# Head norm with one weight product on VectorE, typed strips of one product per head, and new lane orders

### What does this kernel compute?

```python
def _L2_gnn_ref(nodes_embed, node_adj, W, a_src, a_dst, bias, ln_gamma, ln_beta):
    h = jnp.einsum('bnd,hde->bhne', nodes_embed, W)
    e_src = jnp.einsum('bhne,hte->bhtn', h, a_src)
    e_dst = jnp.einsum('bhne,hte->bhtn', h, a_dst)
    weight = 0
    for t in range(5):
        mask = (node_adj == t + 1).astype(h.dtype)[:, None]
        weight = weight + mask * (e_src[:, :, t, :, None] + e_dst[:, :, t, None, :])
    weight = jax.nn.leaky_relu(weight, negative_slope=0.01)
    weight = jnp.where(node_adj[:, None] == 0, -1e9, weight)
    attention = jax.nn.softmax(weight, axis=-1)
    dst = jnp.einsum('bhij,bhje->bhie', attention, h) + bias[None, :, None, :]
    out = jax.nn.relu(dst) + h
    mu, var = out.mean(axis=-1, keepdims=True), out.var(axis=-1, keepdims=True)
    out = (out - mu) / jnp.sqrt(var + 1e-6) * ln_gamma[None, :, None, :] + ln_beta[None, :, None, :]
    return out.transpose(0, 2, 1, 3).reshape(b, n, hh * e)
```

### Which lines change?

The transposed strip now stands twice, on partitions 0 to 63 and 64 to 127. Its high half is written to all 128 rows, and the low half over the second 64. A selector column with two ones per head then adds high and low in one product of 128 rows, where two products of 32 rows stood. The weight row times reciprocal deviation is formed by GpSimd into the buffer `vp`, and VectorE multiplies once where it multiplied twice. A few small tiles share memory. All five lane orders are other strings (the same number of steps for each engine). The fallback for other edge types, which VectorE enters when the count of such edges asks for it, adds its two halves with one copy more.

```diff
-        unit, one_row = sb("unit", [P, 2]), sb("one_row", [P, 2, P], F32R)
+        one_row = sb("one_row", [P, H2, P], F32R)
...
-        lr_half = [[h[:, half, 0:N] for half in (0, 1)] for h in qk]
+        lr_halves = [h[:, 0, 0:N] for h in qk]
...
+        gain = vp
...
# GpSimd, types_mean
                     nc.gpsimd.tensor_tensor(hrs[l][:], hvar[l][:], power[:], ALU.pow).then_inc(sem(l, "C", "hln_rstd"), 1)
+                    pool.wait_ge(sem(l, "C", "hln_rstd"), nth("C", "hln_rstd", at, 1))
+                    pool.wait_ge(sem(l, "C", "o2_ready"), nth("C", "o2_ready", at, 1))
+                    nc.gpsimd.tensor_tensor(by_head(gain[l]), rowt("l2_g").rearrange("p t (h d) -> p t h d", h=H2),
+                                            hrs[l][:, :, None].rearrange("p (t h) e -> p t h e", t=NT).broadcast_to([P, NT, H2, HO]), ALU.mult)\
+                        .then_inc(sem(l, "C", "hln_rstd"), 1)
...
# TensorE, strips
                     for h in range(H2):
-                        strip = slice(HD * (h % 2), HD * (h % 2 + 1))
-                        for half in (0, 1):
-                            m = mm(b[h % 2][:, h // 2, :], one_row[strip, h // 2, :], lr_half[l][half][strip, :], half == 0, half == 1)
-                        m.then_inc(sem(l, "C", "s_psum"), 1)
+                        mm(b[h % 2][:, h // 2, :], one_row[:, h, :], lr_halves[l], True, True).then_inc(sem(l, "C", "s_psum"), 1)
...
# VectorE, start
-            for u in range(2):
-                V.tensor_copy(one_row[:, u, :], unit[:, u:u + 1].broadcast_to([P, P])).then_inc(ones_set, 1)
+            for h in range(H2):
+                V.tensor_copy(one_row[:, h, :], unit[:, h:h + 1].broadcast_to([P, P])).then_inc(ones_set, 1)
...
# VectorE, h2 and rows
-                    V.tensor_copy(ends[l][:, t, :].rearrange("p (r c) -> p r c", c=HD)[:, 0:2, 0:4 * TYPES],
-                                  b[t][:, 1, 0:EC].rearrange("p (r c) -> p r c", r=2)).then_inc(sem(l, "C", "ends_ready"), 1)
+                    V.tensor_copy(ends[l][:, t, :].rearrange("p (w r c) -> p w r c", w=2, c=HD)[:, :, :, 0:4 * TYPES],
+                                  b[t][:, 1, 0:EC].rearrange("p (w r c) -> p w r c", w=1, r=2).broadcast_to([P, 2, 2, 4 * TYPES]))\
+                        .then_inc(sem(l, "C", "ends_ready"), 1)
...
-                    V.tensor_tensor(lr_half[l][1], b[1][:, 0, :], lr_half[l][0].bitcast(F32), ALU.subtract).then_inc(sem(l, "C", "lr_low"), 1)
+                    V.tensor_tensor(lr_halves[l][2 * HD:], b[1][2 * HD:, 0, :], lr_halves[l][2 * HD:].bitcast(F32), ALU.subtract).then_inc(sem(l, "C", "lr_low"), 1)
...
# VectorE, types_gain and types_end
-                    dve.wait_ge(sem(l, "C", "o2_gain"), nth("C", "o2_gain", at, 1))
-                    V.tensor_tensor(o2[l][:], o2[l][:], rowt("l2_g"), ALU.mult).then_inc(sem(l, "C", "o2_gain"), 1)
                 if what == "types_end":
+                    dve.wait_ge(sem(l, "C", "o2_gain"), nth("C", "o2_gain", at, 1))
+                    dve.wait_ge(sem(l, "C", "hln_rstd"), nth("C", "hln_rstd", at, 2))
+                    V.tensor_tensor(o2[l][:], o2[l][:], gain[l][:], ALU.mult).then_inc(sem(l, "C", "o2_gain"), 1)
                     dve.wait_ge(sem(l, "C", "o2_gain"), nth("C", "o2_gain", at, 2))
-                    dve.wait_ge(sem(l, "C", "hln_rstd"), nth("C", "hln_rstd", at, 1))
-                    V.tensor_tensor(by_head(o2[l]), by_head(o2[l]), hrs[l][:, :, None].rearrange("p (t h) e -> p t h e", t=NT).broadcast_to([P, NT, H2, HO]),
-                                    ALU.mult).then_inc(sem(l, "C", "o2_gain"), 1)
-                    dve.wait_ge(sem(l, "C", "o2_gain"), nth("C", "o2_gain", at, 3))
...
# the orders: other strings for all five engines; the first line of one of them
 ORDER = {
-    "vector": ("000001121100101012001010311321122020323131123232121130320233031223120112121210012012212210212112121120121111103012312212"
+    "vector": ("000001010121120011001010311321022231332011232031231211223303012231201312120210211100212212221211110122121111131220221102"
```

More of the change, by code:

```diff
@@ L38 @@
 EVEN = 0.25 * N * N
-OTHERS = 1 + 8 + TYPES * (1 + H2 * 3) + (TYPES - 1) * H2 + 1
+OTHERS = 2 + 8 + TYPES * (1 + H2 * 3) + (TYPES - 1) * H2 + 1
 ROWS = ["bv", "bo0", "ln1_g", "ln1_b", "b2", "ln2_g", "ln2_b", "l1_bias", "l2_g", "l2_b", "bo3"]
@@ L94 @@
 ORDER = {
[L95 to L107, removed]
@@ L108 @@
-    "vector": ("000001121100101012001010311321122020323131123232121130320233031223120112121210012012212210212112121120121111103012312212"
[L109 to L113, removed]
+    "sync": ("1201323013012230"),
@@ new lines @@
+    "gpsimd": ("001221210103131320221111131222221021113002302021220333311003331121333001012121123111320202223020033221113300233322332300"
+        "0020303303000013"),
+    "scalar": ("000101011100101000201122333121101223302111130102023111102212213312222002000022122011322122212231332101133101102333211111"
+        "111111313130232313320221212121222231122111321211121133211311102112020221112121322123132022122101211102302111221130220303"
+        "201110113133331333330332223020100032210200113322330322333302320103333012302120023203333302030222022002110000130013301222"
+        "112111003013031301101102323302330310000333213300020033331233200300200103322323222220212212200310332022323232330222200333"
+        "32232332230321300303222230120020000030001002113133301011301300333300133300033101001101100333313003000030"),
@@ new lines @@
+    "tensor": ("000010110110100210013212302132132131021131201120321102311202122300320120021221012212111212222212111012321310101231332203"
+        "121021311131230323323202101110123213112313121211213213101313113120222021002113211321321032021322101212301301211223123210"
+        "312111313013323322312020120011023113331231012303230303231032230103232013023302330213212002021020130010013320212223220320"
+        "210301013012303223032001233013301023003302332033002301002130313332330232322212000300330332002232323230232002302013220320"
+        "02032023322310020100021012333311030300330130130310313010303131001013030103030030"),
@@ new lines @@
+    "vector": ("000001010121120011001010311321022231332011232031231211223303012231201312120210211100212212221211110122121111131220221102"
+        "312312111311223112223102112013203211212122323121131132131002012101001013313220122123213230323321201221132102311001013212"
+        "310231103230231130123000123010132332333013132121032212313222133311023033012020330310230211331113130002203010033231202320"
+        "031131102102032311203132023122011211203012310312020202230233003200322100333220200223133010123021310213310332203232203320"
+        "203302331330232021301232323323002300230203223023203330332020003002130201202000320303001130332003013310030303330030100303"
+        "102131300033010010331030"),
@@ L130 @@
           "rinv": 1, "pv_done": 2, "ctxT_ready": 1, "c2_ready": 2, "c2_psum": 1, "o2_ready": 1,
-          "hln_step": 8 + 8 + 1, "hln_rstd": 1, "o2_gain": 3, "xc_ready": 1},
+          "hln_step": 8 + 8 + 1, "hln_rstd": 2, "o2_gain": 2, "xc_ready": 1},
     "D": {"mask_again": 1, **LN, "x_bias": 1, "q_high": 1, "q_low": 1, "k_high": 1, "k_low": 1, **HEADS_OF_8, "out_ready": 1, "out_stored": 16},
@@ L207, in build @@
         st, mv = each("st", [P, NT, 6]), each("mv", [P, NT, 2])
-        var, rstd = each("var", [P, NT]), each("rstd", [P, NT])
+        small = each("small", [P, 8])
+        var, rstd, beyond_col = ([a[:, c:d] for a in small] for c, d in ((0, NT), (NT, 2 * NT), (2 * NT, 2 * NT + 1)))
         hst, hmv = each("hst", [P, 8, 6]), each("hmv", [P, 8, 2])
@@ L211, in build @@
         deg = each("deg", [P, 3, NT])
-        beyond_col, beyond_flag = each("beyond_col", [P, 1]), each("beyond_flag", [P, 1], I32)
+        beyond_flag = each("beyond_flag", [P, 1], I32)
+        unit = hst[0][:, 0, 0:H2]
         adjn = [a[:].bitcast(F32) for a in adjr]
@@ L501, in _ @@
                     act.wait_ge(sem(l, "C", "lr_psum"), nth("C", "lr_psum", at, 1))
-                    nc.scalar.activation(lr_half[l][0], b[1][:, 0, :], ACT.Copy).then_inc(sem(l, "C", "lr_ready"), 1)
+                    nc.scalar.activation(lr_halves[l], b[1][:, 0, :], ACT.Copy).then_inc(sem(l, "C", "lr_ready"), 1)
                 if what == "h2":
@@ L538, in _ @@
                     pe.wait_ge(bias_wide, KT)
-                    pe.wait_ge(ones_set, LANES + 4)
+                    pe.wait_ge(ones_set, LANES + 2 * H2)
                     for d in range(KT):
@@ L737, in _ @@
             dve.wait_ge(eye_ready, 2)
-            for u in range(2):
[L739 to L742, removed]
-                V.tensor_copy(one_row[:, u, :], unit[:, u:u + 1].broadcast_to([P, P])).then_inc(ones_set, 1)
+            for h in range(H2):
+                c = HD * (h % 2) + 2 * TYPES * (h // 2)
+                V.tensor_reduce(unit[:, h:h + 1], ident[:].rearrange("p (a d) -> p a d", d=2 * HD)[:, :, c:c + 1], AX.XY, ALU.add).then_inc(ones_set, 1)
```

(18 more changed lines are left out.)

### What does the profiler show before the change?

One profiled execution on the slowest core, in us unless ns is written; L12 is line 12 of the kernel. 1 busy time (PEld: TensorE's weight loads), 2 busy tenths in 40 slices (PEclk: granted clock), 3 DMA queues, 4 the chain that ended last, 5 costly groups with the idle time before them and its releaser, 6 DMA issues.

```text
span 535.9 us, 11813 instructions; the slowest of 8 cores (534.5 to 535.9 us)
## 1 busy us (share of the span) xinstructions
PE 495.7 (93%) x4170; PEld 413.8 (77%) x4170; DVE 437.8 (82%) x1643; ACT 367.5 (69%) x1086; POOL 163.8 (31%) x155
## 2 busy tenths in 40 slices
PE   2989999999999999998999999999999997969897
PEld 1978888978787889765988878987798986648765
DVE  5698854799987899898999777799976999899653
ACT  3399972447659436999529985679855249984994
POOL 1172050831324422411544212072533431045000
PEclk9999999999999999999999999999999999998999
DMA  8940000000000020001000011000000000000002
GB/s 219 306 137 1 2 1 2 1 2 2 1 23 0 1 61 1 2 2 39 22 1 1 2 61 41 2 1 1 2 2 0 2 1 3 1 1 2 2 1 78
DMA packets 10657, 13.83 MB, mean 26 GB/s; under 512 B 992, under 2 KB 9312, under 8 KB 10592
## 3 DMA queue, kind: packets, MB, share of 16 engines
q1 hardware_dynamic: 10592, 13.03, 8.0%
HBM read 10.93 MB, written 2.10 MB: 24 GB/s over the span
## 4 chain that ended last, share of the span: by engine, by line
PE 52%; ACT 22%; DVE 21%; issue 3%; DMA 1%; POOL 0%; DVEq 0%; SPq 0%; ACTq 0%
PE bank L511 42%; ACT pr L474 11%; PE bank L610 6%; ACT pT L481 6%; DVE pr L841 3%; PE bank L552 2%; DVE st L779 2%; DVE pT L860 1%; DMA pT<-wqkv 1%; ACT pr L469 1%; DVE z L802 1%; PE bank L634 1%; DVE pr L906 1%; DVE qk L833 1%; DVE hst L983 1%
## 5 line engine op out<-in xcount | busy, mean ns | idle before, releaser
L474 ACT ACTIVATE pr<-pr,nmax 128x256 f32<-128x256 f32 x320 | 160.0, 510 | 9.2 <-DVE nmax L841 6.6
L358 POOL TENSOR_TENSOR rstd<-var,power 128x2 f32<-128x2 f32 x48 | 35.2, 735 | 247.3 <-DVE var L784 246.9
L841 DVE CUSTOM_DVE_ANT_0 pr<-bank,mask 128x256 f32<-128x256 f32 x256 | 94.7, 418 | 16.8 <-PE bank L511 16.7
L481 ACT ACTIVATE pT<-bank 128x512 f32<-128x512 f32 x160 | 92.0, 597 | 16.4 <-PE bank L610 15.9
L610 PE MATMUL bank<-ident,pr 128*128 128x128 f32 x640 | 91.6, 277 | 8.5 <-DVE nmax L841 4.4
L610 PEld LDWEIGHTS bank<-ident,pr 128*128 128x128 f32 x640 | 71.4, 141 | 21.9 <-issue 9.9
L511 PE MATMUL bank<-qk 32*128 32x256 f32 x768 | 59.5, 293 | 5.7 <-DVE qk L833 2.4
L474 ACT ACTIVATION_READ_ACCUMULATOR pr<-pr,nmax 128x1 f32 x320 | 64.7, 202 | 0.0
L511 PEld LDWEIGHTS bank<-qk 32*128 32x128 f32 x768 | 48.5, 184 | 17.2 <-issue 4.0
L511 PE MATMUL bank<-w_s,pr 128*128 128x256 f32 x256 | 60.3, 382 | 0.0
L451 ACT ACTIVATE qk<-bank 128x512 fp32r<-128x512 f32 x32 | 19.1, 597 | 55.8 <-PE bank L552 55.6
(11 more groups left out here) (147 smaller groups left out, 1103.7 us busy)
## 6 DMA issues: line engine op xcount, KB each, us to landing
x<-x SPq DMA_DIRECT2D x8, 256.0 KB, 3.1
adji<-adj SPq DMA_DIRECT2D x8, 256.0 KB, 6.0
out<-x SPq DMA_DIRECT2D x8, 256.0 KB, 2.1
pT<-w SPq DMA_DIRECT2D x1, 1024.0 KB, 12.6
w_s<-w SPq DMA_DIRECT2D x1, 1024.0 KB, 11.2
pT<-wqkv SPq DMA_DIRECT2D x1, 768.0 KB, 7.2
rows_s<-rows SPq DMA_DIRECT2D x1, 768.0 KB, 10.0
pr<-wqkv SPq DMA_DIRECT2D x1, 768.0 KB, 12.6
```

The lines of the kernel that those rows point to most:

```text
L358: nc.gpsimd.tensor_tensor(rstd[l][:], var[l][:], power[:, 0:NT], ALU.pow).then_inc(sem(l, s, "ln_rstd"), 1)
L474: nc.scalar.activation(pr[l][:, h % GROUP, t, :], pr[l][:, h % GROUP, t, :], ACT.Exp, scale=-1.0, bias=nmax[l][:, h, t:t + 1], accum_out=r ...
L481: nc.scalar.activation(pT[l][:, h % GROUP], b[h % 2][:], ACT.Copy).then_inc(sem(l, s, "pT_ready"), 1)
L841: V.tensor_tensor_reduce(pr[l][:, h % GROUP, t, :], b[h % 2][:, t, :], mask[l][:, t, :], -QSCALE, HUGE, ALU.add, ALU.min, nmax[l][:, h, t: ...
```

### What were the times without the change?

| | |
|---|---|
| median of 3 runs | 540.4 us |
| the profiled execution: own time, span of its slowest core | 538.03 us, 535.9 us |
| spans of the 8 cores | 534.5 to 535.9 us |
| TensorE (PE) busy in the first, second and last 67 us | 53.87, 65.18, 54.60 us |
| VectorE (DVE) busy in the same stretches | 53.33, 47.03, 45.38 us |
| granted TensorE clock, mean of the 8 cores | 0.994 to 0.997 |

### What was predicted before the run?

TensorE was taken to bound the kernel, busy for 93% of the span. VectorE's 1.3 us and up to 1 us of TensorE, less about 1 us for start and end latency, left 1.2 us: 539.2 us, range 535.0 to 543.3.

### What happened to the run time?

Change in run time: -0.37%.

| | before | after |
|---|---|---|
| median, 18 runs each in the same series | 539.85 us (538.59 to 541.11) | 537.5 us (536.66 to 539.22) |
| ratio, 95% interval | | 0.9963 [0.9953, 0.9973] |
| profiled execution: own time, span of its slowest core | 538.03, 535.9 us | 536.74, 534.8 us |
| granted TensorE clock, by core | 0.994 to 0.997 | 0.984 to 0.994 |

A forecast was written before the change was run, and what follows sets the result against it.

The forecast's parts named there:

- TensorE gives 1 us by the strips: Strips: four full-height products take about 0.61 us where eight narrow ones took 0.73; 0.12 us a graph, 1 us in all.
- VectorE wins 7 us, less 0.6 us for the wider copies: Head norm: products of 865 and 692 ns become one of about 692 ns, 0.87 us a graph; wider copies take back 0.6.
- About a fifth of what VectorE saves comes off the kernel: Sum: of 6 us of VectorE work saved, about a fifth lies on the chain (21%), which gives 1.3 us.
- The chain from the power to the new x grows by 1.1 us a graph: Head norm: from the power's end, 1.56 us becomes 2.66 us; four lanes mostly cover it, the last graphs may show it.
- The start and the longer latency at the end cost about 1 us: Sum: the kernel's start and the longer latency at its end together take back about 1 us.
- The strongest way to a slower end: A late GpSimd product holds VectorE at types_end and all four lanes, 0.4 us in each of eight graphs: 543.6 us.
- The new orders move waits everywhere and make up the range: All lane orders: waits move by more than the 1.2 us sum, which gives the range 535.0 to 543.3 us.

### Why was the prediction right, and where it was not?

The forecast was 539.2 us for 540.4 us before, a gain of 0.2%, within 535.0 to 543.3 us. Measured were 537.5 us, beside 539.85 us before in the same series, a gain of 0.37%. The direction and the range held; the reasons held in part.

**The main cause of the measured gain is the head norm together with orders that fit it; the two were measured to pay only together.** The new orders on the old code took 1.0037 of the time before. The new code, head norm and strips, in the old orders took 1.0098. Head norm and new orders without the strips took 0.9960, and the whole change 0.9963. In the new orders the head norm is worth 0.77% (4.2 us) without the strips, and 0.40% with them (1.0003 became 0.9963). On the new code the new orders are worth 1.35% (7.3 us). The head norm without the strips was not run in the old orders, so the share of the strips in the 1.0098 is not shown. Part of the loss with the new orders alone goes with the granted clock: cores with a mean clock of 0.989 to 0.991 spanned 537.8 us before, 536.4 us with the new orders alone and 533.3 us with the head norm on top.

- *TensorE gives 1 us by the strips.* The mechanism was read rightly: narrow products already overlap, so half of them gone wins little. Its size was off: four full-height products occupied TensorE for 0.73 us in a graph, and so had eight narrow ones, where 0.61 us was forecast. In the whole kernel both took 5.9 us. The Trainium skill, "TensorEngine Tiling (Array Packing)", section "Key Properties", says that different tiles can work in parallel. The trace agrees: a lone product of 256 columns took 0.28 us and a second one beside it 0.11 us more, so eight one after another would take 1.05 us (an estimate from these two), and the eight of 32 rows took 0.73 us. On top of the head norm the strips changed nothing that can be measured (0.9960 and 0.9963). Without the head norm they moved the ratio from 1.0037 to 1.0003. Cores with a mean granted clock of 0.989 to 0.991 show 0.6 us of that (536.4 and 535.8 us); the rest, and why the strips give it only there, stays open.

- *VectorE wins 7 us, less 0.6 us for the wider copies.* The copies were sized rightly: they cost 0.7 us more (3.1 became 3.8 us). But two products of 865 and 692 ns in the mean became one of 1092 ns, not of 692 ns, so this term was mis-sized, by 0.4 us a graph. The two groups together won 3.0 us; the whole busy time fell by 1.7 us only, from 437.8 to 436.1 us. The remaining product collides with GpSimd: it waits for GpSimd's product, and GpSimd starts its next piece of work at that very moment. In the kernel after:

```profile
184.14 1.93 POOL L368 TENSOR_SCALAR mask<-adjr 128x512 bf16<-128x512 f32 x1
184.16 1.14 DVE L1003 TENSOR_TENSOR ctxT<-ctxT,vp 128x512 f32<-128x512 f32 x1 [1.00 <-POOL vp L408]
185.33 0.69 DVE L1006 TENSOR_TENSOR x<-ctxT,x 128x512 f32<-128x512 f32 x1
```

  The kernel before had this collision too: four of its eight products with the reciprocal deviation started up to 0.2 us behind a mask and took 0.97 to 1.14 us, the other four 0.68 to 0.71 us. So its 865 ns in the mean, beside 692 ns for the product with the weight row, could have been a warning. In the kernel before:

```profile
421.24 1.93 POOL L365 TENSOR_SCALAR mask<-adjr 128x512 bf16<-128x512 f32 x1
421.26 1.14 DVE L997 TENSOR_TENSOR ctxT<-ctxT,hrs 128x512 f32<-128x512 f32 x1 [0.27 <-POOL hrs L402]
```

  With the mask moved ahead of the power, the same product took 0.69 us where GpSimd stayed idle, and up to 1.74 us where a two-operand sum or product took the mask's place. The Trainium skill, "SBUF — State Buffer", section "SBUF: two separate sides", says that a VectorE operation with two SBUF inputs and a GpSimd operation that reads SBUF take one port pair in turn. The trace agrees that they block each other; but beside a mask of 1.93 us VectorE was done after 1.14 us, so the mask didn't keep it out for its whole length.

- *About a fifth of what VectorE saves comes off the kernel, 1.3 us, because VectorE has 21% of the chain that ended last.* This step failed. In the new orders the head norm took 3.9 us off VectorE's busy time (438.3 to 434.4 us) and 4.2 us off the kernel. In the old orders head norm and strips together took 0.9 us off it (437.8 to 436.9 us), and the kernel took 5.3 us more. The share of the chain was no rate at which busy time turns into time.

- *The chain from the power to the new x grows by 1.1 us a graph, and other lanes cover it.* GpSimd's product took 1.11 us and not 1.28 us. From the start of the power to the end of the new x the mean of eight graphs went from 4.21 to 4.96 us. In the old orders the new code had 4.92 us, and VectorE waited 8.4 us in all for GpSimd's product, in six graphs, against 2.6 us in four graphs in the new orders. The new orders set VectorE's last step of the head norm later: 36 steps of other lanes stand between `types_mean` and `types_end`, counted over the eight graphs, where 24 stood. In the new orders the old head norm has 5.22 us for the same stretch, and the new one 4.96 us. So in the old orders the change makes the lane's chain longer, and in the new ones shorter. But that room alone isn't the whole difference: with `types_end` moved later in five graphs of the old orders, and the step behind it in three, VectorE's wait fell to 3.5 us, TensorE's wait for the next stage's input rose from 10.1 to 13.2 us, and the kernel took 1.0111. What else in the five strings matters was not taken apart.

- *The start and the longer latency at the end cost about 1 us.* No run measured this term by itself. In the last graph the stretch from the power to the new x grew from 3.85 to 4.82 us; how much of it reached the end of the kernel isn't shown.

- *The strongest way to a slower end: GpSimd's product comes late and holds VectorE and all four lanes, 543.6 us.* The wait did come, with the orders left as they were, and that kernel took 546.15 us. The new orders cut the wait from 8.4 to 2.6 us. Whether the wait caused the slow end isn't shown, as the kernel was no faster once most of it was gone.

- *The new orders move waits everywhere and make up the range.* This step failed too. The orders were taken for noise around a sum of work. They decide the sign: the same code was at 1.0098 in the old ones and at 0.9963 in the new, a difference six times the gain that was forecast for the work. They also move the granted clock: in the new orders its mean was 0.988 to 0.989, where 0.994 stood. The sum of small terms came out 0.8 us from the measured gain, with the terms for TensorE's and VectorE's work too large, too low a rate between VectorE's work and time, and the main one, the fit of orders and code, missing; its nearness was luck.

### What carries over to other kernels?

Where every engine has a fixed order, price a change of durations and a change of order together: measure the code in both orders before the gain is put down to either. An engine's share of the chain that ended last doesn't say how much of its saved time comes off the kernel; here a fifth was taken, and the runs showed more than the whole in one order and a loss in the other. Work that is moved to an idle engine lengthens the lane's chain and can collide with the engine that it relieves; look for what the helper starts at the moment at which it releases the other. A wait that is taken away need not be won: here 4.9 us less on VectorE came with 3.1 us more on TensorE, and the kernel was no faster. And look at the granted clock before a small loss or gain is put down to waits.

### What did the runs show of the hardware?

- A product of two SBUF operands on VectorE, 128x512, f32, took 0.69 us with GpSimd idle. It took 1.14 us when a GpSimd mask had started 0.02 us before it, but 0.69 us, in the last graph of the kernel before, beside a mask that had started 0.7 us before it. It took 1.53 to 1.74 us when it started 0.1 to 0.7 us behind the start of a GpSimd sum or product of two operands.
- Eight matmuls of 32 rows and four of 128 rows, each of 256 columns, occupied TensorE alike, 0.73 us in the typical graph; over eight graphs both came to 5.9 us.
- The granted clock of TensorE dipped at other times in the new orders. In stretches of 4 us of the kernel after, on its slowest core (start:end, length, busy, granted clock, DMA share, GB/s):

```profile
464.00:468.00 4.00, 2.14 (x19) 0.91 0.00 0
468.00:472.00 4.00, 3.25 (x22) 0.50 0.00 0
472.00:476.00 4.00, 4.00 (x28) 0.74 0.02 4
```

  TensorE was idle for almost half of the first stretch, and the second ran at the lower level, 1.2 GHz. In the kernel before, the same three stretches had the full clock, 1.00, and the dip came at 480 to 488 us, with 0.75 and 0.83. Over the 18 executions of the kernel after, the cores with a mean clock of 0.997 spanned 532.3 us (median of 11) and those with 0.984 spanned 535.1 us (median of 35). So a core with the longer dips took 2.8 us more, which is more than the change won, and they fall on some cores in one execution and on others in the next; the slowest core had 0.984 to 0.990 in each of the 18.
